# The GRU node update is moved into the edge stage of layer 1 of a graph network

### Which function is being tuned?

```python
def _L1_gnn_ref(node_features, edge_indices, edge_features, ...):
    src, dst = (edge_indices[0], edge_indices[1])
    edge_inputs = jnp.concatenate([node_features[src], node_features[dst], edge_features], axis=1)
    h = edge_inputs @ W1 + b1
    ...                                  # layer norm over the features, ln_g, ln_b
    h = jax.nn.relu(h)
    messages = h @ W2 + b2
    gate = jax.nn.sigmoid(edge_features @ gate_w + gate_b)
    messages = messages * gate
    agg = jax.ops.segment_sum(messages, dst, num_segments=node_features.shape[0])
    gi = agg @ W_ih.T + b_ih
    gh = node_features @ W_hh.T + b_hh
    i_r, i_z, i_n = jnp.split(gi, 3, axis=1)
    h_r, h_z, h_n = jnp.split(gh, 3, axis=1)
    r = jax.nn.sigmoid(i_r + h_r)
    z = jax.nn.sigmoid(i_z + h_z)
    n = jnp.tanh(i_n + r * h_n)
    return (1.0 - z) * n + z * node_features
...
x = _layernorm(x + _L0_gnn_ref(...), axis=-1)
x = _layernorm(x + _L1_gnn_ref(...), axis=-1)
```

### Which lines change?

`edge_stage1` and `node_stage1` become one stage, `layer1_stage`, in the manner of layer 0: the engines run the GRU of a pair of tiles in the slots of the edge groups, each step of it in a fixed slot, 3 groups later (`BEHIND`) than layer 0 does its first step on a pair. `pre` gets three banks instead of four and is filled and read in thirds of three, three and two chunks; `out` gets two instead of three, taken in turn; the two banks that come free hold the GRU's transposes and gates. Layer 0 now also stores its turned node rows (`x1T`), and layer 1 loads them, so that they aren't turned again. The sums' extra column and the biases go through the matmul as float32 and not as three bf16 parts each. DVE writes the normalised rows of a pair in one pass (`final`), and they are stored pair by pair; before, DVE and ACT shared that at the end.

The core of the diff (what goes out with `node_stage1` stands above):

```diff
+                        sp.wait_ge(x1T_evac, i + 1)
...
+                        for t in range(2):
+                            there = s.x1T[bass.ds(tiles[t] * P, P), :]
+                            sp.dma_start(there, x1T[:, t, :]).then_inc(x1T_out, 16)
...
+                            act.wait_ge(x1T_out, i * 32)
...
+BEHIND = 3
+THIRDS = [(0, 3), (3, 6), (6, G)]
...
+def layer1_stage(nc, s, ins, result):
...
+    LAST = START + BEHIND + 4 * (PAIRS - 1) + 12
...
-        pre = ps("pre1", [P, 4, 2, 256], F32)
-        out = ps("scattered1", [P, 3, 512], F32)
+        pre = ps("pre1", [P, 3, 512], F32)
+        out = ps("scattered1", [P, 2, 512], F32)
+        bank_n, bank_rz = ps("bank_n", [P, 512], F32), ps("bank_rz", [P, 2, 2 * D], F32)
+        T_ps, s_ps = bank_n[:, 0:2 * P], bank_n[0:1, 2 * P:4 * P]
+        n_ps = bank_n.rearrange("p (t a d) -> p t a d", t=2, a=2)
...
+                        i = pair_at(q, o, BEHIND + 1)
...
+                            for t in range(2):
+                                sp.dma_start(xT[:, t, :], s.x1T[bass.ds(tiles[t] * P, P), :]).then_inc(xT_in, 16)
...
+                        i = pair_at(q, o, BEHIND + 12)
...
+                            sp.wait_ge(final_made, i + 1)
...
+                            for t in range(2):
...
+                                sp.dma_start(rows_of(result, tiles[t], last_one), final[rows, t, :]).then_inc(stored, 16)
...
-                        for half in range(2):
+                        for third, (first, end) in enumerate(THIRDS):
                             if used(g, 2):
-                                pe.wait_ge(pre_used, g * 2 + half - 3)
-                            for k in range(4 * half, 4 * half + 4):
-                                nc.tensor.matmul(pre[:, k // 2, k % 2, 0:W], efT[par][:, k // 2, :],
+                                pe.wait_ge(pre_used, g * 3 + third - 5)
+                            for k in range(first, end):
+                                bank, at = slot[k]
+                                nc.tensor.matmul(pre[:, bank, at:at + W], efT[par][:, k // 2, :],
                                                  w1e2[:, k % 2, :], start=True, stop=False)
-                                last = nc.tensor.matmul(pre[:, k // 2, k % 2, 0:D], hotT[par][:, k * P:(k + 1) * P],
+                                last = nc.tensor.matmul(pre[:, bank, at:at + D], hotT[par][:, k * P:(k + 1) * P],
                                                         s.near[:, bass.ds(tiles[k], 1), :], start=False, stop=True)
...
-                            bank, at = slot[k]
-                            if used(g, 4) and at == 0:
...
-                                pe.wait_ge(added, (g - 4) * G + min(k + 3, G) + 1)
+                            third, at = slot[k]
+                            bank = (q + 1 + third) % 2
+                            if third == 2 and at == 0:
+                                pe.wait_ge(added, (g - 3) * G + THIRDS[0][1] + 1)
+                            elif used(g, 4) and at == 0:
+                                pe.wait_ge(added, (g - 4) * G + THIRDS[third + 1][1] + 1)
                             last = nc.tensor.matmul(out[:, bank, at:at + W], hotw[par][:, k, :], z[par][:, k, :],
                                                     start=True, stop=True)
                             if k in (2, 5, 7):
                                 last.then_inc(scattered, 1)
...
+                def nodes(g, q, o):
+                    i = pair_at(q, o, BEHIND)
...
+                        pe.wait_ge(sums_made, i + 1)
...
+                            pe.wait_ge(t2_made, i)
+                        for t in range(2):
+                            nc.tensor.transpose(T_ps[:, t * P:(t + 1) * P], sums[:, t, 0:D], s.ident_f[:, :])
+                            last = nc.tensor.transpose(s_ps[:, t * P:(t + 1) * P], sums[:, t, D:W], s.ident_f[:, :])
+                        last.then_inc(T_made, 1)
+                    i = pair_at(q, o, BEHIND + 2)
...
+                        pe.wait_ge(T_evac, i * 2 + 2)
+                        pe.wait_ge(xT_in, i * 32 + 32)
...
+                        for t in range(2):
...
+                            nc.tensor.matmul(bank_rz[:, t, :], T[:, t, :], wfold[:, 0:2 * D], start=True, stop=False)
+                            nc.tensor.matmul(bank_rz[:, t, :], xT[:, t, :], whh[:, 0:2 * D], start=False, stop=False)
+                            last = nc.tensor.matmul(bank_rz[:, t, :], ends, aug_w[:, 0:2 * D], start=False, stop=True)
+                        last.then_inc(rz_made, 1)
+                        for t in range(2):
...
+                            for side, rows, weight in ((0, T[:, t, :], wfold), (1, xT[:, t, :], whh)):
+                                nc.tensor.matmul(n_ps[:, t, side, :], rows, weight[:, 2 * D:3 * D],
+                                                 start=True, stop=False)
+                                last = nc.tensor.matmul(n_ps[:, t, side, :], ends,
+                                                        aug_w[:, (2 + side) * D:(3 + side) * D], start=False, stop=True)
+                        last.then_inc(n_made, 1)
+                loop_slots(pe, steps, nodes, LAST)
...
+                def nodes(g, q, o):
+                    i = pair_at(q, o, BEHIND - 1)
...
+                        act.wait_ge(added, min(g - 3, GROUPS) * G + 1 if isinstance(g, int) else g * G - 3 * G + 1)
...
+                        for t in range(2):
+                            last = nc.scalar.copy(sums[:, t:t + 1, :], acc[:, bass.ds(tiles[t], 1), :])
+                        last.then_inc(sums_made, 1)
+                    i = pair_at(q, o, BEHIND + 1)
...
+                        act.wait_ge(T_made, i + 1)
...
+                        nc.scalar.copy(T[:, :, :], T_ps.rearrange("p (t d) -> p t d", t=2)).then_inc(T_evac, 1)
+                        nc.scalar.copy(augT[0:1, :], s_ps).then_inc(T_evac, 1)
+                    i = pair_at(q, o, BEHIND + 9)
...
+                        act.wait_ge(var_made, i + 1)
...
+                        nc.scalar.activation(g_ln[:, :], mv[:, :, 1], ACT.Ln, bias=eps[:, 0:1]).then_inc(g_ln_made, 1)
+                        act.wait_ge(g_ln_made, i + 1)
...
+                        nc.scalar.activation(g_rstd[:, :], g_ln[:, :], ACT.Exp, scale=-0.5).then_inc(g_rstd_made, 1)
+                    i = pair_at(q, o, BEHIND + 7)
...
+                        act.wait_ge(t2_made, i + 1)
...
+                        nc.scalar.activation(new[:, :, :], t2[:, :, :], ACT.Tanh).then_inc(new_made, 1)
+                    j = pair_at(q, o, BEHIND + 3)
...
+                        act.wait_ge(rz_made, j + 1)
...
+                        nc.scalar.activation(rz[:, :, :], bank_rz[:, :, :], ACT.Sigmoid).then_inc(gates, 1)
...
+                        act.preload_act_table_set("natural_log_exp_and_others")
+                loop_slots(act, steps, nodes, LAST)
...
-                        for half in range(2):
-                            dve.wait_ge(pre_made, g * 2 + half - 1)
-                            cut = slice(4 * half, 4 * half + 4)
-                            dve.tensor_tensor(h[other][:, cut, :],
-                                              pre.rearrange("p b t d -> p (b t) d")[:, cut, 0:W],
-                                              crows[p1][:, cut, :], ALU.add).then_inc(pre_used, 1)
+                        for third, (first, end) in enumerate(THIRDS):
+                            dve.wait_ge(pre_made, g * 3 + third - 2)
+                            cut = slice(first, end)
+                            made = pre[:, third, 0:(end - first) * W].rearrange("p (k d) -> p k d", d=W)
+                            dve.tensor_tensor(h[other][:, cut, :], made, crows[p1][:, cut, :],
+                                              ALU.add).then_inc(pre_used, 1)
...
+                def nodes(g, q, o):
+                    i = pair_at(q, o, BEHIND + 8)
...
+                        dve.wait_ge(new_made, i + 1)
...
+                        dve.tensor_tensor(y[:, :, :], new[:, :, :], part[:, :, :], ALU.mult).then_inc(mixed_up, 1)
+                        dve.wait_ge(mixed_up, i + 1)
...
+                        dve.tensor_tensor(y[:, :, :], y[:, :, :], kept[:, :, :], ALU.add).then_inc(y_made, 1)
+                    j = pair_at(q, o, BEHIND + 4)
...
+                        dve.wait_ge(gates, j + 1)
+                        dve.wait_ge(n_made, j + 1)
...
+                        dve.tensor_tensor(t1[:, :, :], rz[:, :, 0:D], n_ps[:, :, 1, :], ALU.mult).then_inc(t1_made, 1)
...
+                        dve.wait_ge(y_made, i + 1)
...
                         for t in range(2):
+                            last = dve.bn_stats(stats[:, t, :], y[:, t, :])
                         last.then_inc(stats_made, 1)
...
+                        dve.wait_ge(t1_made, j + 1)
...
+                        dve.tensor_tensor(t2[:, :, :], t1[:, :, :], n_ps[:, :, 0, :], ALU.add).then_inc(t2_made, 1)
...
```

(121 more changed lines are left out.)

329 lines of the change are left out of this document (90 added, 239 removed).

### What did one profiled run look like?

The page is one execution under the profiler, slowest core; times in us unless marked ns, Lnnn a source line. Parts: engine busy times, 40 slices in busy tenths (PEclk is TensorE's granted clock), DMA queues, the critical chain, the costliest instruction groups (busy, mean ns, idle before and its releaser), DMA issues. The chain is left out here.

```text
span 5240.5 us, 106603 instructions
## 1 busy us (share of the span) xinstructions
PE 3509.2 (67%) x20538; PEld 3126.2 (60%) x20539; DVE 4010.6 (77%) x15613; ACT 2243.9 (43%) x6325; POOL 3346.4 (64%) x3474
## 2 busy tenths in 40 slices
PE   6642666666666666666657677767776766676797
PEld 5531556555555565655547676766776766666564
DVE  6996667777777777777758888888888888888455
ACT  1210333333333333333336555555555555555233
POOL 0002777777777777777747777777777777777110
PEclk9755677777777777777768888888889888988698
DMA  2112445555555555555534444444444444444102
GB/s 86 55 28 82 131 134 142 144 142 141 141 142 142 142 141 141 142 143 142 140 82 103 101 101 101 100 101 101 103 100 104 103 100 102 103 101 98 24 22 62
DMA packets 626599, 565.15 MB, mean 108 GB/s; under 512 B 375069, under 2 KB 492208, under 8 KB 626264
## 3 DMA queue, kind: packets, MB, share of 16 engines
q0 software_dynamic: 133952, 329.07, 23.6%
q1 hardware_dynamic: 492568, 235.20, 17.4%
HBM read 531.82 MB, written 38.38 MB: 109 GB/s over the span
## 5 line engine op out<-in xcount | busy, mean ns | idle before, releaser
L1658 POOL DMA_INDIRECT crows<-c,cols x1664 | 1666.3, 1001 | 514.2 <-issue 467.2
L1214 POOL DMA_INDIRECT bxrows<-bx,cols x1664 | 1617.0, 972 | 509.0 <-issue 506.9
L1259 PE MATMUL scattered<-bxrows,hotw 128*128 128x129 f32 x3328 | 699.1, 378 | 633.8 <-DVE hotw L1420 633.2
L1259 PEld LDWEIGHTS scattered<-bxrows,hotw 128*128 128x128 f32 x3328 | 601.6, 271 | 717.5 <-DVE acc L1417 634.2
L1714 PE MATMUL scattered<-z,hotw 128*128 128x129 f32 x3328 | 603.9, 354 | 555.6 <-DVE hotw L1832 555.6
L1714 PEld LDWEIGHTS scattered<-z,hotw 128*128 128x128 f32 x3328 | 553.3, 255 | 594.5 <-issue 576.1
L1699 PE MATMUL pre<-w1e,efT 128*128 128x129 f32 x3328 | 685.4, 289 | 84.0 <-DVE h L1802 75.0
L1417 DVE TENSOR_TENSOR acc<-acc,scattered 128x129 f32 x1664 | 470.8, 283 | 332.2 <-ACT mask L1330 328.7
L1811 DVE SCALAR_TENSOR_TENSOR z<-h,rstd,ln_g 128x128 f32<-128x128 f32 x1664 | 576.7, 347 | 157.6 <-issue 157.6
L1249 PE MATMUL pre<-near,hotT 128*128 x3328 | 573.0, 343 | 133.4 <-DVE h L1396 101.1
L1701 PE MATMUL pre<-near,hotT 128*128 x3328 | 658.9, 280 | 0.0
(11 more groups left out here) (283 smaller groups left out, 5503.4 us busy)
## 6 DMA issues: line engine op xcount, KB each, us to landing
spread<-place_rows SPq DMA_DIRECT2D x416, 256.0 KB, 3.4
ef<-in_edge_attr SPq DMA_DIRECT2D x1664, 32.0 KB
bxrows<-bx,cols POOLq DMA_INDIRECT x1664
crows<-c,cols POOLq DMA_INDIRECT x1664
cols<-columns SPq DMA_DIRECT2D x416, 8.0 KB, 1.8
x_a<-in_x SPq DMA_DIRECT2D x97, 64.0 KB
x_b<-in_x SPq DMA_DIRECT2D x97, 64.0 KB
x<-x_ SPq DMA_DIRECT2D x97, 64.0 KB
```

The costliest lines, as they stand in the source:

```text
L1214: pool.indirect_dma_start(out=bx[q][:, k, 0:2 * D], out_offset=None, in_=s.bx[:, :], in_offset=bass.IndirectOffsetOnAxis(ap=cols[q][:, 0, ...
L1259: last = nc.tensor.matmul(out[:, k // 2, k % 2, 0:W], hotw[v % 2][:, k, :], bx[v][:, k, D:D + W], start=True, stop=True)
L1658: pool.indirect_dma_start(out=crows[q][:, k, 0:D], out_offset=None, in_=s.c[:, :], in_offset=bass.IndirectOffsetOnAxis(ap=cols[q][:, 0, k: ...
```

### How fast was the old version?

| stretch (us) | what runs | PE | DVE | ACT | POOL | PEclk |
|---|---|---|---|---|---|---|
| 700 to 2500 | layer 0, edges and nodes | 1176.80 | 1356.09 | 688.13 | 1370.22 | 0.75 |
| 2800 to 4700 | layer 1, edges | 1347.56 | 1595.51 | 1104.67 | 1455.07 | 0.88 |
| 5000 to 5050 | layer 1, nodes | 50.00 | 26.06 | 15.19 | 6.40 | 1.00 |

### Faster or slower?

New time over old: 1.137, so slower.

The changed kernel took 5903.34 us, the median of ten runs (5899.53 to 5936.15), and the kernel before, timed beside it, 5204.7 us (5174.47 to 5218.81). The ratio is 1.137, with an interval of 1.1337 to 1.1405: slower by some 699 us, where faster had been forecast.

A forecast was written before the change was run, and what follows sets the result against it. DVE was expected to become layer 1's limit in place of GpSimd. From 5215 us, 322 us saved and 100 us added for longer edge groups (between 62 and 139) gave 4993 us; predicted 4990 us, range 4925 to 5075 us.

The forecast's parts named there:

- What the change removes: Layer 1's node stage: some 350 us on the path go, a 28 us tail stays after the edges, saving 322 us.
- DVE's own share: Layer 1's edge slots: with the GRU's operations DVE needs 43.0 us a pair against GpSimd's 41.7, and becomes the limit.
- The late `pre`: Layer 1's edge slots: TensorE's GRU matmuls, some 5 us, make the next `pre` late by 1 to 2 us a pair.
- The rotation of two scatter banks: Layer 1's `out` banks: TensorE and DVE wait mutually every slot, 1.8 us a group, 340 us; chance of slower 0.03.

### Why was the prediction wrong?

The main cause: taking PSUM banks from the edge stage tied TensorE to DVE inside each slot. With two banks the scatter waits for DVE's additions of the same slot, and the GRU's transposes wait until DVE has read the bank that they share with the pair ahead. So TensorE lost its lead, and what it did or waited for came on top of DVE's time. A group of layer 1 went from 10.42 to 15.83 us. The kernel took 5364 us instead of 5903 with the scatter's third bank back alone, 5548 us with the transposes one slot later alone, and 5086 us with both. That is 0.980 of the kernel before on its chip, where the changed kernel takes 1.137, and with the same number of GRU operations in the edge slots. (The third bank was had by letting n's sums overwrite those of r and z, so that the kernels with it show the time and do not compute the GRU.)

- **What the change removes** was right but for its tail. The node stage of 350 us went; I took 28 us for what is left behind the edges, and 42 us were measured, at a granted clock of 0.50. The saving is 310 us, not 322.
- **DVE's own share** was right. I forecast that DVE would become the limit with 43.0 us a pair of tiles. With the third bank back, the transposes later and the bias matmuls left out, the profile shows no wait of DVE for another engine, and a pair took 42.6 us.
- **The late `pre`** is the step that failed. I let TensorE's GRU matmuls, "some 5 us" by the node stage's rows, make the next `pre` late by 1 to 2 us a pair. In the changed kernel DVE waited 560.7 us for `pre` in 139 groups, 16.1 us a pair. In them are the wait in the scatter, the transposes' wait and the GRU matmuls. The whole pair is 63.3 us: the 43.0 us of DVE's own that I forecast, these 16.1 us, 3.3 us more of register loads ahead of `z` and 0.9 us of issue ahead of `h`. The GRU matmuls themselves took 11.05 or 8.24 us in turn and not 5, for two reasons. The change makes the bias matmuls float32, and I gave that no price: in the node stage, at a granted clock of 1.00, a pair's matmuls take 4.84 us (5007.42 to 5012.26), and here, with the third scatter bank and also at 1.00, 6.60 us. And the clock fell: over a block of 11.05 us it was 0.54. I don't know why it fell there. TensorE had waited 2.34 us for DVE shortly before the block, but without the bias matmuls the block ran at 1.00 behind a like wait of 2.33 us.
- **The rotation of two scatter banks** was named as the strongest way to slower, at 1.8 us a group, with a chance of slower of 0.03. Its size was nearly exact: put into the kernel before alone, the smaller banks cost 1.73 us a group (12.15 against 10.42), and 346 us by the profiled spans or 409 us by the times, against the 340 us named. What failed was taking it as unlikely: the wait asks for DVE's additions of the same group, so it holds in each slot, and the diff shows it. One turn of the loop (scatter, `pre`, `h`, three additions, scatter) took 12.50 us there, above the 10.42 us that GpSimd set. And I took that rival as a sum by itself, not as what takes away the lead that all the other terms relied on.
- **The transposes' wait** was not seen. They write the bank from which DVE reads for `t2` of the pair ahead, and both were put into the same slot, with DVE's read at its end. TensorE stood 7.3 us a pair. With the transposes one slot later and nothing else changed, the kernel took 5548 us.
- The accounts close: by the two profiles the last addition of an edge chunk ends at 4888.7 us before and at 5895.9 us after, 1007 us later; less the 310 us saved behind the edges that makes 697 us, which is the difference of the spans (5938.0 against 5240.5 us).

### What carries over to other kernels?

Before work is moved into the idle time of a pipelined loop, write down for each buffer it shares in which slot it is freed and in which it is wanted; where both are the same slot, walk the loop of waits once with durations, and compare it with the period. Busy shares say nothing of that: TensorE was busy 71% of the time before, but what it lived on was being ahead of DVE. When PSUM banks are given away, a third buffer that is hardly busy can be the one that keeps two engines apart.

### What did the runs show of the hardware?

- Behind the waits in the loop the clock was lower for a time. In the kernel before with the smaller banks alone, two windows of one turn, behind a wait of 2.25 us and later in it:

```profile
4016.68:4024.40 7.72, 6.46 (x33) 6.23 (x33) 6.39 (x23) 3.29 (x5) 6.09 (x6) 0.58 0.40 92
4024.40:4029.18 4.78, 2.54 (x21) 2.35 (x20) 2.56 (x9) 2.75 (x17) 3.67 (x4) 0.97 0.38 94
```

  In the first window TensorE's clock is mostly at the lower of its two levels (1.2 of 2.4 GHz), and the same pair of matmul records takes 0.64 us there and 0.39 us after the clock has risen. The Trainium skill's page TensorE: Matmul & The Clock Gate, section HAM oscillation — how this bites in real kernels, tells of a kernel whose every tile of work starts at the lower clock because of the wait before it. This trace agrees in part, with 0.58 against 0.97: the first 1.14 us behind the wait of 2.25 us still had a granted clock of 1.00, and it was 0.50 only behind the next wait, 1.26 us for ACT.

- DVE's register loads ahead of `z` show as 1.58 us of issue a group in the changed kernel (219.4 us for 139 groups), where the reads of `pre` had to wait for TensorE. They show as 0.77 us (116.1 us for 150 groups) with the third scatter bank, the later transposes and no bias matmuls, where none of the reads waited for TensorE. The instructions are the same. That the loads then run beside the reads of `pre` is my reading of the order in the timeline; it was not tried by itself.

- A matmul with two rows of weights in float32 took about as long as one with 128: 473 and 459 ns a record in the changed kernel (two rows of biases; `g_T` with `wfold`). The node stage of the kernel before had the biases as twelve rows in bf16, in one record of 231 ns where float32 has two records; the lines are of the changed kernel and of that stage:

```profile
L1783 PE MATMUL bank_n<-aug_w,augT 2*128 2x128 f32 x280 | 105.0, 473 | 0.0
L1781 PE MATMUL bank_n<-wfold_sb,g_T 128*128 128x128 f32 x140 | 50.5, 459 | 0.0
```

```profile
L1979 PE MATMUL n_ps<-aug_w,augT 12*128 12x128 bf16 x196 | 45.2, 231 | 0.0
```
